# Macaron block: copies of turned heads and projections on ScalarE, multiply and add on GpSimd, and later turns of both

**Profiler page.** One profiled execution on the slowest core, in us unless ns is written; L12 is line 12 of the kernel. 1 busy time (PEld: TensorE's weight loads), 2 busy tenths in 40 slices (PEclk: granted clock), 3 DMA queues, 4 the chain that ended last, 5 costly groups with the idle time before them and its releaser, 6 DMA issues.

```text
span 230.1 us, 6004 instructions
## 1 busy us (share of the span) xinstructions
PE 205.6 (89%) x1754; PEld 106.5 (46%) x1754; DVE 194.6 (85%) x776; ACT 144.1 (63%) x255; POOL 106.3 (46%) x211
## 2 busy tenths in 40 slices
PE   0598999998997899989999998999998999999993
PEld 0557668465333233333443333533334334479763
DVE  5889969758987999999999999999999998837611
ACT  2253463632249788878678878687787796840540
POOL 3544325192383776967354446244532687303000
PEclk9999999999999999999999999999999999999998
DMA  6642206558044202661122022012200024102411
GB/s 191 164 184 93 94 0 213 175 155 280 3 140 140 71 20 63 200 199 51 37 68 71 2 71 69 14 59 69 69 2 2 4 95 124 63 0 70 116 46 46
DMA packets 21055, 20.33 MB, mean 88 GB/s; under 512 B 2086, under 2 KB 19884, under 8 KB 21036
## 3 DMA queue, kind: packets, MB, share of 16 engines
q1 hardware_dynamic: 20208, 19.57, 26.8%
q10 hardware_dynamic: 828, 0.53, 0.8%
HBM read 12.52 MB, written 7.37 MB: 86 GB/s over the span
## 4 chain that ended last, share of the span: by engine, by line
PE 64%; DVE 19%; issue 6%; ACT 4%; POOL 4%; DMA 2%; DVEq 0%; SPq 0%; POOLq 0%; ACTq 0%
PE PS L951 13%; PE PS L893 11%; PE PS L841 11%; PE PS L819 10%; DVE PS L1206 8%; PE PS L917 5%; DVE nmax L1206 3%; PE PS L807 2%; DMA x_sb<-in_L_attn_x 2%; PE PS L976 2%; POOL PT L606 2%; PE PS L935 2%; PE PS L855 1%; DVE xn L1114 1%; PE PS L863 1%
## 5 line engine op out<-in xcount | busy, mean ns | idle before, releaser
L1206 DVE CUSTOM_DVE_ANT_0 PS<-PS,causal 128x512 f32<-128x512 f32 (+3 forms) x256 | 116.4, 530 | 6.0 <-PE PS L893 4.9
L704 ACT ACTIVATE PT<-PS 128x512 f32<-128x512 f32 x160 | 87.0, 596 | 17.5 <-PE PS L917 15.8
L606 POOL TENSOR_SCALAR_AFFINE_SELECT PT<-PT 128x512 f32<-128x512 f32 x64 | 39.4, 635 | 45.1 <-ACT PT L704 44.7
L893 PE MATMUL PS<-kb,qb 48*128 48x512 bf16 (+3 forms) x256 | 54.2, 301 | 4.9 <-DVE nmax L1206 3.4
L917 PE MATMUL PS<-qb,kb 51*128 51x128 bf16 (+3 forms) x256 | 52.7, 301 | 0.3 <-ACT PT L704 0.2
L951 PE MATMUL PS<-PT,v_st 128*32 128x256 f32 (+2 forms) x640 | 50.3, 390 | 2.0 <-ACT yT_raw L739 1.7
L893 PEld LDWEIGHTS PS<-kb,qb 48*128 48x128 bf16 x256 | 18.1, 94 | 44.3 <-DVE nmax L1206 28.0
L1206 DVE DVE_READ_ACCUMULATOR2_ANT nmax<- 128x1 f32 x256 | 37.0, 144 | 0.0
L518 POOL TENSOR_TENSOR rstd<-var_eps,mhalf 128x4 f32<-128x4 f32 x12 | 12.8, 1070 | 40.3 <-DVE var_eps L1104 40.2
L841 PE MATMUL PS<-w2e,hT 128*128 128x128 f32 x256 | 31.2, 276 | 0.0
L841 PEld LDWEIGHTS PS<-w2e,hT 128*128 128x128 f32 x256 | 30.2, 192 | 2.1 <-issue 2.0
(11 more groups left out here) (94 smaller groups left out, 204.2 us busy)
## 6 DMA issues: line engine op xcount, KB each, us to landing
even_bc<-even_rows SPq DMA_DIRECT2D x8, 512.0 KB, 3.6
qb<-q_rows SPq DMA_DIRECT2D x32, 96.0 KB, 2.3
kb<-k_rows SPq DMA_DIRECT2D x32, 96.0 KB, 2.4
q_rows<-qp SPq DMA_DIRECT2D x4, 384.0 KB, 2.9
k_rows<-kp SPq DMA_DIRECT2D x4, 384.0 KB, 2.7
x_sb<-in_L_attn_x SPq DMA_DIRECT2D x4, 256.0 KB, 5.5
q_rows<-qp SPq DMA_DIRECT2D x4, 256.0 KB, 3.1
k_rows<-kp SPq DMA_DIRECT2D x4, 256.0 KB, 3.0
```

What stands on the lines that cost most here:

```text
L606: pool.affine_select(out=part, in_=part, compare_op=ALU.is_ge, fill=0.0, base=0, pattern=[[0, 4], [1, P]], channel_multiplier=-1).then_inc ...
L704: act.activation(PT[:, j % 2, c * 512:(c + 1) * 512], e_bank(j, c), ACT.Exp).then_inc(exp_done, 1)
L893: return pe.matmul(dst, rows_of(qb, hh, j, ROWS)[:, i * P:w], rows_of(kb, hh, j, ROWS)[:, 0:w])
L1206: return dve.tensor_tensor_reduce(out=src, in0=src, in1=causal[:, T - src.shape[1]:T], scale=-1.0, scalar=-NEG, op0=ALU.add, op1=ALU.min, ...
```

**Old kernel.**

| What | Value |
|---|---|
| Median of three runs | 232.08 us |
| The profiled execution's own time | 231.85 us |
| Its span in the trace | 230.1 us |
| TensorE matmul (PE) busy | 205.6 us (89%) |
| VectorE (DVE) busy | 194.6 us (85%) |
| ScalarE (ACT) busy | 144.1 us (63%) |
| GpSimd (POOL) busy | 106.3 us (46%) |
| Chain that ended last, by engine | PE 64%, DVE 19%, issue 6%, ACT 4%, POOL 4% |
| Mean granted TensorE clock | 0.997 of full speed |

**Reference program.**

```python
x = x + 0.5 * ffn(layernorm(x), W1, b1, W2, b2, scale)      # hidden size 512, exact gelu, weights modulated per batch
x = x + attention(layernorm(x), w_attn, b_attn, w_proj, b_proj)
x = x + 0.5 * ffn(layernorm(x), W1, b1, W2, b2, scale)

def attention(x, w_attn, b_attn, w_proj, b_proj):
    q, k, v = split(x @ w_attn + b_attn)                     # 16 heads of 8
    a = softmax(where(causal, q @ k.T / sqrt(8), -inf))
    return (a @ v) @ w_proj + b_proj
```

**Patch.** ScalarE copies the turned heads from PSUM to `yq_out` in SBUF, VectorE takes the reciprocal from there two chunks later, and GpSimd multiplies, between its masks, with `rden` double-buffered. The second transposes (YT) move from four groups behind to five, the projection from four to seven; ScalarE copies the projection to `p_out`, and GpSimd adds x1. Both SBUF buffers reuse the raw weights. The projection of batch 2 (B - 2) leaves the loop and is done after the first group behind it; the last batch's heads and projection stay on VectorE. TensorE's and ScalarE's loops now begin at batch 2, with batch 1 unrolled. The diff, with the declarations of semaphores left out:

```diff
@@ -130,10 +130,13 @@
         nmax_p = sb("nmax_p", [P, NT, 2, 3, 2], BF16)
         nmaxT = sb("nmaxT", [12, 2, T], BF16)
         yT_raw = sb("yT_raw", [P, T])
-        rden = sb("rden", [P, NT, 8])
+        rden = sb("rden", [P, 2, NT, 8])
         y_all = sb("y_all", [P, NT, C])
         yT = sb("yT", [P, T])
+
+        p_out = w1_raw[:, :, :]
+        yq_out = w2_raw[:, 0:NT * 8 * (HD + 1)].rearrange("p (i h d) -> p i h d", i=NT, h=8)
@@ -290,12 +295,13 @@
         EVEN = "S0 S1 V0 S2 S3 V1 M S4 S5 V2 S6 S7 V3 S8 S9 V4"
         ODD = "S0 S1 V0 Y S2 S3 V1 M S4 S5 V2 S6 S7 V3 S8 S9 V4"
-        LAST = "S0 S1 V0 Y S2 S3 V1 M S4 S5 YT V2 S6 S7 PROJ V3 S8 S9 V4"
-        STEPS = [order.split() for order in (EVEN, ODD, EVEN, LAST)]
+        FIRST = "S0 S1 V0 S2 S3 V1 M S4 S5 YT V2 S6 S7 V3 S8 S9 V4"
+        THIRD = "S0 S1 V0 S2 S3 V1 M S4 S5 PROJ V2 S6 S7 V3 S8 S9 V4"
+        STEPS = [order.split() for order in (FIRST, ODD, THIRD, ODD)]
         V_PARTS = ((0, 0, 256), (0, 256, 512), (1, 128, 512), (2, 256, 512), (3, 384, 512))
-        LATER = {"S": 0, "V": 3, "M": 1, "Y": 4, "YT": QUADS, "PROJ": QUADS}
+        LATER = {"S": 0, "V": 3, "M": 1, "Y": 4, "YT": QUADS + 1, "PROJ": QUADS + 3}
         def later(what):
             return LATER[what.rstrip("0123456789")]
@@ -322,8 +328,14 @@
         def ring_bank(b, j, what):
             return ring_ps[:, END[j, what] if at_end(b, j, what) else turn(j, what) % BANKS, :]
+        def late_proj(b):
+
+            return isinstance(b, int) and b == B - 2
+
         def proj_bank(b):
-            return ring_bank(b, QUADS - 1, "YT" if isinstance(b, int) else "PROJ")
+            if late_proj(b):
+                return ring_ps[:, 3, :]
+            return ring_bank(b, QUADS - 1, "YT" if at_end(b, QUADS - 1, "YT") else "PROJ")
         def ring_before(b, j, what):
@@ -343,14 +355,13 @@
                 if at:
                     b2, q = at[0], 4 * at[0] + at[1]
                     if was == "Y":
-                        return [(y_norm, pair(*at) + 1)]
+                        return [(yq_ok, pair(*at) + 1)]
                     if was == "M":
                         return [(mT_ok, q + 1)]
                     if was == "YT":
                         return [(yT_ok, b2 + 1)]
                     if was == "PROJ":
-
-                        return [(s_max, S_CHUNKS * (4 * step + QUADS - 1) + before_part(QUADS - 1, was) + 1)]
+                        return [(p_evac, b2 + 1)]
                     return [(s_max, S_CHUNKS * q + int(was[1:]) + 1)]
         def split(eng, b, full, parts, rest, done, evac, steps):
@@ -606,14 +617,39 @@
                     pool.affine_select(out=part, in_=part, compare_op=ALU.is_ge, fill=0.0, base=0,
                                        pattern=[[0, 4], [1, P]], channel_multiplier=-1).then_inc(p_masked, 1)
+            def normalise(b, j):
+
+                n = pair(b, j)
+                pool.wait_ge(yq_ok, n + 1)
+                pool.wait_ge(rden_ok, n + 1)
+                dst = y_all[:, :, 8 * (j // 2) * HD:8 * (j // 2 + 1) * HD].rearrange("p i (h d) -> p i h d", d=HD)
+                pool.tensor_tensor(dst, yq_out[:, :, :, 0:HD],
+                                   view(rden[:, n % 2, :, :], [[8, NT], [1, 8], [0, HD]]), ALU.mult).then_inc(y_norm, 1)
+
+            def add_x1(b):
+
+                pool.wait_ge(p_evac, b + 1)
+                pool.wait_ge(bproj_added, b + 1)
+                pool.tensor_tensor(tiles(x2_sb, b), p_out, tiles(x1_sb, b), ALU.add).then_inc(x2_ok, 1)
+
             def attention(b, steps=range(QUADS)):
                 for j in steps:
-                    for n, step in ((1, split_max), (2, stage_v), (2, mask_p)):
+                    for n, step in ((1, split_max), (2, stage_v)):
                         at = back(b, j, n)
                         if at:
                             step(*at)
-
+                    at = back(b, j, 2)
+                    if at:
+                        mask_p(*at, [0])
+                    if j % 2 == 1 and back(b, j, 4):
+                        normalise(*back(b, j, 4))
+                    if j == 3 and back(b, j, 8):
+                        add_x1(back(b, j, 8)[0])
+                    if j == 2:
+                        add_bproj(b)
+                    if at:
+                        mask_p(*at, [1, 2, 3])
             split_max(0, 0)
             split_k(pool, B - 2)
@@ -631,8 +667,11 @@
                     if n < 3:
                         part, step = next(late)
                         part(pool, B - 1, [step])
-                    else:
-                        add_bproj(2 * (n - 3) + half)
+                    elif n == 3 and half == 0:
+                        normalise(*back(b, j, 4))
+                    elif n == 4 and half == 0:
+                        add_bproj(0)
+                        add_bproj(1)
             attention(1, [3])
             with pool.Fori(2, B) as b:
                 attention(b)
@@ -643,9 +682,11 @@
             rstd_of(ln(2, 1))
             stage_v(B - 1, 2)
             mask_p(B - 1, 2)
+            add_x1(B - 2)
+            stage_v(B - 1, 3)
+            mask_p(B - 1, 3, [0, 1, 2])
             rstd_of(ln(2, 2))
-            stage_v(B - 1, 3)
-            mask_p(B - 1, 3)
+            mask_p(B - 1, 3, [3])
             for b in range(B):
                 if b == B - 1:
                     rstd_of(ln(2, b))
@@ -738,26 +779,49 @@
                 act.wait_ge(pv_done, 4 * b + j + 1)
                 act.activation(yT_raw[:, :], y_ps, ACT.Copy).then_inc(y_evac, 1)
+            def yq_rows(b, j):
+
+                n = pair(b, j)
+                act.wait_ge(yq_done, n + 1)
+                if j % 4 == 3:
+
+                    act.wait_ge(y_norm, n)
+                yq = ring_bank(b, j, "Y").rearrange("p (i h d) -> p i h d", i=NT, h=8)
+                act.activation(yq_out, yq[:, :, :, 0:HD + 1], ACT.Copy).then_inc(yq_ok, 1)
+
+            def proj_out(b):
+                act.wait_ge(proj_done, b + 1)
+                need(act, x2_ok, b)
+                act.activation(p_out, proj_bank(b).rearrange("p (i c) -> p i c", i=NT), ACT.Copy
+                               ).then_inc(p_evac, 1)
+
             def proj_rows(b):
                 act.wait_ge(yT_done, b + 1)
                 act.activation(yT[:, :], ring_bank(b, QUADS - 1, "YT"), ACT.Copy).then_inc(yT_ok, 1)
             def attention(b, steps=range(QUADS)):
                 for j in steps:
-                    for n, step, args in ((2, exps, (range(0, 4),)), (1, max_rows, ()), (2, exps, (range(4, 6),)),
-                                          (QUADS, proj_rows, ()), (2, exps, (range(6, 10),)), (3, y_out, ())):
+                    for n, step, args in ((2, exps, (range(0, 2),)), (QUADS, yq_rows, ()), (2, exps, (range(2, 4),)),
+                                          (1, max_rows, ()), (2, exps, (range(4, 6),)), (QUADS + 1, proj_rows, ()),
+                                          (2, exps, (range(6, 8),)), (QUADS + 3, proj_out, ()), (2, exps, (range(8, 10),)),
+                                          (3, y_out, ())):
                         at = back(b, j, n)
-                        if step is proj_rows:
-                            if at and j == QUADS - 1:
+                        if step is yq_rows:
+                            if at and j % 2 == 1 and not (isinstance(b, int) and b == B):
+                                step(*at)
+                        elif step in (proj_rows, proj_out):
+                            if at and j == (0 if step is proj_rows else 2):
                                 step(at[0])
                         elif at and not (step is y_out and at[1] % 2 == 0):
                             step(*at, *args)
             attention(0, [2, 3])
-            with act.Fori(1, B) as b:
+            attention(1)
+            with act.Fori(2, B) as b:
                 attention(b)
             attention(B, [0])
+            proj_out(B - 2)
             x_for_ffn(1, 0)
             attention(B, [1])
             x_for_ffn(1, 1)
@@ -799,6 +863,7 @@
                 if (kind, b) == (2, 0):
                     pe.wait_ge(s_max, S_CHUNKS * NQ)
+                    pe.wait_ge(p_evac, B - 1)
                 if (kind, b) == (1, B - 2):
                     pe.wait_ge(gelu_done, HB * (B - 1) + 2)
@@ -971,7 +1036,9 @@
             def proj(b):
                 pe.wait_ge(yT_ok, b + 1)
-                bank = proj_bank(b) if isinstance(b, int) else take_bank(b, QUADS - 1, "PROJ")
+                if late_proj(b):
+                    pe.wait_ge(s_max, S_CHUNKS * NQ)
+                bank = proj_bank(b) if late_proj(b) or at_end(b, QUADS - 1, "YT") else take_bank(b, QUADS - 1, "PROJ")
                 for i in range(NT):
                     last = pe.matmul(bank[:, i * P:(i + 1) * P], yT[:, i * P:(i + 1) * P], wproj[:, :])
                 last.then_inc(proj_done, 1)
@@ -1055,11 +1122,13 @@
```

(32 more changed lines are left out.)

**Forecast.** VectorE was taken to set the pace through the middle of attention, until TensorE's own order of work takes over. The sum was 232.1 - 3.5 + 1.75 = 230.35 us, predicted as 230.4 us, range 228.4 to 232.6 us.

**After the run.** Change in run time: +0.31%.

The changed kernel takes 232.84 us (median of eight runs, 232.28 to 233.10) against 231.94 us beside it; the ratio is 1.0031, with a 95% interval of 1.0016 to 1.0045. It is slower by 0.9 us. The profiled execution took 233.1 us, with a span of 231.4 us.

A forecast was written before the change was run, and what follows sets the result against it.

The forecast's parts named there:

- the lead at the end of attention: End of attention: the last maxima were expected about 3.5 us sooner, out of 4.6 us taken off VectorE.
- what the tail gives back: Behind the loop: batch 2's second transposes and projection add 0.66 + 1.09 = 1.75 us where TensorE has no room.
- VectorE is relieved of 4.6 us: Attention: six multiplications at 424 ns (2.5 us) and three additions at 685 ns (2.1 us) leave VectorE.
- VectorE sets the pace: Middle of attention: VectorE, busy 24.36 and 24.43 of 25 us, limits the groups, so relieving it shortens them.
- TensorE's idle time in the loop: Attention loop: about 2.2 us idle per 25 us, some 7 us overall, lets TensorE follow most of VectorE's relief.
- GpSimd's added work fits in its waits: GpSimd, busy 11 to 15 us of 25, was expected to take the added work within its waits.
- The other side: End of attention: ScalarE's copies and GpSimd's addition stall TensorE, tail grows 2 to 3 us, 233.2 us; slower: chance 0.20.

**Why the prediction missed.**

The main cause of the slowdown is the order of work behind attention, not the work that was moved. GpSimd had the rstd of batch 2's layernorm (the factor one over the standard deviation, from VectorE's statistics) ahead of its last mask of attention, and it waited there for VectorE; with those two swapped and nothing else, the kernel took 231.76 us instead of 232.84 (ratio to the kernel before 0.9991 instead of 1.0031). TensorE had a new wait, ahead of the first layernorm transposes behind attention, for ScalarE's copy of the late projection; with that one gone too, it took 230.76 us (0.9949). The two queue places are worth 1.08 and 1.00 us; with both mended the change is a gain of 1.2 us, as it stands a loss of 0.9 us. Against the forecast of 230.4 us two of its terms failed, by about 1.5 us each: the lead at the end of attention, and what the tail gives back.

**VectorE is relieved of 4.6 us.** Right: 194.6 us busy before, 190.0 after, from six multiplications at 424 ns and three additions at 685 ns.

**VectorE sets the pace, so most of it (3.5 us) arrives at the end of attention.** This step failed. The last maxima came 2.0 us sooner (2.3 us with the rstd behind the last mask, which is the same kernel up to there, profiled at full clock). All of that was there by the end of batch 1 (116.31 us against 118.50), which no longer has the second transposes and the projection of batch 0 in it: 28.84 us instead of 31.36. Batches 2 and 3, which have them, took 31.44 and 31.42 us against 31.34 and 31.32, though VectorE was 1.25 us less busy in each.

VectorE's busy share of 97 to 98% was a true limit of the groups in which TensorE has no transposes of rows and no projection to do, and the change moved these two pieces into just such groups. In the last batch of the loop the two groups that lost VectorE's work became shorter (7.86 to 7.48 us and 9.09 to 7.92). The two groups that got the second transposes and the projection became longer (7.18 to 7.76 us and 7.19 to 8.26), and VectorE now waits in them for score tiles. In the sum nothing was left. The prediction counted TensorE's idle time in the loop as room for this work, wherever it lay. But the ring of four PSUM banks, which score tiles share with this side work, lets TensorE be only a few score tiles ahead, and a turn of side work takes both its time and one of the banks.

VectorE's idle time in a batch is three gaps. The one of 0.98 us behind the projection is TensorE's time: with the projection's matmuls left out it fell by 0.77 us and the batch by 0.76 us, and with the 0.69 us addition put back on VectorE and ScalarE's copy of the projection gone, the batches did not get longer (31.25 and 30.97 us). The one of 0.46 us, where the heads are turned, is gone in that same kernel, and stays when only the matmuls are left out: it comes with ScalarE's copy or GpSimd's addition. The one of 0.48 us behind the second transposes was not taken apart. No run kept the transposes and the projection in their old places with VectorE relieved, so what the relief alone is worth stays open.

The Trainium skill, "Perfetto Trace Analysis", section "Optimizing Scalar/DVE Operations", says that offloading work from a saturated VectorE to ScalarE or GpSimd may make sense. In the two batches of the loop here, with VectorE busy 98% of the time, it brought nothing; the "may" has to be read from who waits for whom.

**The tail gives back 1.75 us, the transposes and the projection moved there.** The term was there but under-sized: counted from the last transposed maxima to the second feed-forward the change lost 3.27 us (a lead of 1.99 us turned into a lag of 1.28). Of that 2.07 us went before the heads of the last batch's first half were turned, 0.96 of it the wait for ScalarE's copy, as the time without that wait shows. The other 1.11 us is put down to the moved work; that it is less than 1.75 us fits with 0.35 us that TensorE had idled there before, but no run splits it further. And 1.20 us went behind the turned heads, to the last mask. Both waits were in the diff, as a line each, and the prediction summed only durations of instructions.

**GpSimd's added work fits in its waits.** In the loop nothing speaks against it: GpSimd is busy 17.7 of 31.4 us, and each of VectorE's gaps ends on TensorE. Behind the loop what hurt was not an added operation but an old one, the 1.02 us rstd, whose input now came at 193.61 us.

**The other side, 233.2 us, through copies between the exponentials and GpSimd's addition ahead of the masks.** The size was near (232.84) and the place was right (the tail lost more than 3 us), but the nearness is in part luck, as the mechanism was largely another. GpSimd's addition had ended at 187.3 us, before the next mask could start at 189.7; an old operation, the rstd, stood in the way. ScalarE's copy did hold TensorE up, through a wait ahead of the layernorm transposes and not between exponentials.

**What to carry to other kernels.**

When work goes off the engine that looks full, look for what else that time was hiding: if the engine that feeds it has side work of its own in each round, the relief can return as idle time. Side work moved into a round that has no slack lengthens that round. When a result is made later than before, walk through every in-order queue that holds a consumer of it, and ask which independent, urgent operation now stands behind that consumer; here an operation of 1.02 us in the wrong place and one wait cost 2.08 us together, more than the 1.75 us of TensorE's work that moved there.

**What was not expected of the hardware.**

In the profiled execution of the change the granted clock of TensorE fell to half (1.2 GHz of 2.4) for about 3.4 us, from 76.6 to 80.0 us, in batch 0 of attention. Two more of its eight executions had a mean clock as low (0.991 and 0.993), the other five had 1.000:

```profile
70.00:76.60 6.60, 5.11 (x40) 2.16 (x40) 5.29 (x20) 5.94 (x11) 2.83 (x7) 1.00 0.29 98
76.60:80.00 3.40, 3.40 (x23) 0.90 (x22) 3.40 (x17) 2.07 (x5) 2.66 (x6) 0.51 0.25 76
80.00:84.00 4.00, 4.00 (x56) 1.41 (x48) 4.00 (x17) 3.40 (x8) 2.58 (x6) 0.99 0.13 37
```

Ahead of the fall TensorE had been busy 5.11 of 6.60 us. The kernel before kept its full clock there, after 5.62 of 6.60 us busy. So did, in their profiled executions, the kernels with the rstd behind the mask (5.16 us busy), with the projection's matmuls left out (5.20), and with the batches unrolled (5.26). Where it fell, GpSimd took up batch 0's last maxima at 87.24 to 87.55 us, otherwise at 87.02 to 87.14: 0.1 to 0.5 us later. It isn't the cause of the slowdown: the change's five runs at full clock took 232.28 to 232.98 us, all above the eight runs of the kernel before beside them (231.79 to 232.19), and the kernel with both queue places mended had the fall in its profiled execution and took 230.92 us in it. Why the clock falls in one execution and not in the next was not tried.

Unrolling gained nothing: with the same operations in the same order, the two unrolled batches took 31.63 and 31.60 us instead of 31.44 and 31.42, and each gap of VectorE was 0.02 to 0.06 us longer. These are one profiled execution of each kernel; over all runs the unrolled kernel took 233.10 to 233.52 us and the change 232.28 to 233.10. Why is not shown.
